# Eight cores, decoder layer with a mixture of experts: the last sum of the experts made by identity products on TensorE, and a new order of the work of the last stages

## The chip, the cores and the metric

The kernel runs on all 8 cores of one Trainium2 chip. Each core computes 2 of the 16 batch elements ("images" below, b = 0 and 1) and no core exchanges data with another. The time is that of the slowest core on the device, in microseconds (us). Engines are named as in the profile: PE (TensorE), PEld (its weight loads), DVE (VectorE), ACT (ScalarE), POOL (GpSimd), SP (SyncE, which here issues the DMAs).

## The reference

```python
x = _layernorm(x + _attn(x, x, x, ..., True), ln1_g, ln1_b)             # causal self attention
x = _layernorm(x + _attn(x, encoder_output, encoder_output, ...), ln2_g, ln2_b)   # 1601 context keys
x = _layernorm(x + _moe(x, router_w, router_b, e_w1, e_b1, e_w2, e_b2), ln3_g, ln3_b)

def _moe(x, rw, rb, w1, b1, w2, b2):
    router_weights = jax.nn.softmax(xf @ rw + rb, axis=-1)
    topw, topi = jax.lax.top_k(router_weights, K)                        # K = 2 of E = 8
    topw = jax.nn.softmax(topw, axis=-1)
    combine = jnp.zeros((T, E), xf.dtype).at[jnp.arange(T)[:, None], topi].add(topw)
    h = jax.nn.gelu(jnp.einsum('td,edf->etf', xf, w1) + b1[:, None, :], approximate=False)
    eo = jnp.einsum('etf,efd->etd', h, w2) + b2[:, None, :]
    out = jnp.einsum('etd,te->td', eo, combine)
```

Sizes: 256 tokens per image (two tiles of 128, QT = 2), width D = 128, hidden width FF = 512 (FC = 4 chunks of 128), 8 experts, float32.

## The kernel before

The program is written engine by engine, with semaphores between them. One string, ORDER, names the work steps in one order for the whole core; every engine runs through the same list and does its own part of each step, strictly in that order. So a place in the string sets the order on each engine at once, and also which of the three working banks of PSUM a product gets: each step that needs one takes the next bank in turn, and PE may write it only when the reader of three uses before has emptied it.

The last stages are these. The cross attention of image 1 ends (scores L554, exponentials L909, sums L601). Then come, for each image b and each expert e:

- `hidden`: PE makes the hidden layer in 12 products (L786 to L788: 4 chunks by 3 products of parts, high and low), ACT takes the GELU into `ht` (L839), and the high part `h_hi` is cut by ACT (L935, L942) or, for the first half of some experts, by DVE (L1182). DVE makes the low part `h_lo` of the first half (L1184).
- `hidden_lo`: the same for the second half, with `h_lo` at L1189.
- `expert_out`: PE makes the output in 12 products (L801 to L803), the second six of which wait for the second half of `h_lo`. DVE adds the bias, multiplies by the routing weight and writes `scaled` (L1199; `acc` for expert 0), and POOL adds it into `acc` (L1345). The three are called e0.3 and so on below, for expert 3 of image 0.

The routing of image 1 (`route`, steps 0 to 9, L969 on DVE; steps 1 and 7 are powers on POOL, L1338) runs between the experts of image 0. It ends in `r_comb` (L1167), which PE transposes (`comb_t`, L774), DVE copies, and SP spreads through DRAM to all partitions.

At the end of each image stand `sum_t` (PE transposes `acc` back to tokens by rows, L663; DVE adds the residual `x2r` and writes `y_e`, L1206), `stat3` (mean and variance, L1026 and L1030, then the subtraction L1215), `rstd3` (on POOL, L1249 and L1251), `apply3` (L1221) and `out` (the DMA, L518).

```python
                elif name == "sum_t":
                    wait_full(dve, op)
                    ...
                    tt(y["e"][:], bank(op)[:, 0:QT * D].rearrange("p (q d) -> p q d", d=D), x2r[b][:], ALU.add
                       ).then_inc(emptied(op), 1)
```

Of the kernel before, what the change touches and what calls it, by code (L numbers as in the profile page):

```python
# [24 lines left out]
ALU = mybir.AluOpType  # L25
# [7 lines left out]
P = 128  # L33
# [126 lines left out]
msuxxu2xsmxsumsumxsxxxums22st22uuussxxu222ssu2uu22222sussux2suyxxwxxsusususxxxxxxuxwsyuuwu233h3333h3hhh3j3wh33  # L160
3hjjhh3h3h33h33jjhch3h3jhhj3jhhhhhooojhjhjhhhhcjhjhhjhjjooooooo
# [39 lines left out]
def decoder_layer(nc, a, out):  # L201
    with ExitStack() as ctx:
# [77 lines left out]
        def pair_of(name, shape, dt=F32):  # L280
            return [(f"{name}{n}", shape, dt) for n in range(2)]
# [13 lines left out]
                     *pair_of("scaled", [P, S]), *pair_of("comb_rows", [P, E, S]),  # L295
                     *[(f"w{n}_{part}", [P, E, FF], F32R) for n in (1, 2) for part in ("hi", "lo")])
        ht, h_hi, h_lo, x2_hi, x2_lo, acc, scaled, comb_rows = (late[2 * n:2 * n + 2] for n in range(8))
        w1_hi, w1_lo, w2_hi, w2_lo = late[16:]
# [224 lines left out]
        def _(pe):  # L523
# [142 lines left out]
            for op in PLAN:  # L666
# [138 lines left out]
                elif name == "sum_t":  # L805
                    pe.wait_ge(added, (E - 1) * (b + 1))
                    transposed(op, [acc[b][:, qt * P:(qt + 1) * P] for qt in range(QT)])
# [137 lines left out]
        def _(dve):  # L945
# [77 lines left out]
            def stats(z, b):  # L1023

                for qt in range(QT):
                    nc.vector.bn_stats(bst[z][:, b, qt, :], y[z][:, qt, :]).then_inc(y_stat[z], 1)  # L1026
# [5 lines left out]
            for op in PLAN:  # L1032
# [83 lines left out]
                elif name == "stat":  # L1116
                    stats(side, b)
# [73 lines left out]
                elif name == "expert_out":  # L1191
# [218 lines left out]
```

## Time and profile before

| | us |
|---|---|
| median of 3 runs | 296.72 (296.48 to 296.86) |
| the profiled execution's own time | 296.99 |
| its span on the slowest core (core 7) | 295.4 |
| spans of the eight cores | 290.9 to 295.4 |
| PE busy, share of the span | 261.1 (88%) |
| DVE | 225.0 (76%) |
| ACT | 202.3 (68%) |
| POOL | 118.5 (40%) |

The span runs from the first to the last instruction of a core, and the execution's own time is 1.6 us longer than the longest span. Busy times are shares over the whole program. The change touches only the part from about 220 us on, so that part has to be read by itself.

### The profile page before, as it was taken

How to read it: one execution, taken by the hardware profiler on the slowest of the kernel's cores; microseconds unless marked ns; L12 is line 12 of the kernel's file. 1: busy time of each engine (PE TensorE's matmuls, PEld its weight loads, DVE VectorE, ACT ScalarE, POOL GpSimd, SP SyncE). 2: the span in 40 equal slices, each digit the busy share in tenths (PEclk: the TensorE clock that was granted, in tenths of full speed). 3: DMA queues.
4: the chain of work that ended last, by engine and by line, in shares of the span. 5: the costliest groups of instructions: out<-in, count | busy, mean ns of one | idle time of the engine just before them, and what ended most of it. 6: DMA issues, size and time to landing. Idle time of an engine off the chain costs nothing.

```text
span 295.4 us, 8584 instructions; the slowest of 8 cores (290.9 to 295.4 us)
## 1 busy us (share of the span) xinstructions
PE 261.1 (88%) x2701; PEld 143.8 (49%) x2701; DVE 225.0 (76%) x465; ACT 202.3 (68%) x305; POOL 118.5 (40%) x191
## 2 busy tenths in 40 slices
PE   7688897888899889999999998999989889989980
PEld 4553445533242434444343433334332579979970
DVE  1765556678767899898899999988916578898983
ACT  3336764656346667788787986989999777967730
POOL 8016441319580011300101088767185559432342
PEclk9999999999558999999999999999999999999995
DMA  6931124302817850000000022313100240004001
GB/s 161 243 119 55 55 62 89 83 0 70 169 14 163 199 132 2 1 2 3 3 0 2 2 74 86 94 53 99 34 0 3 82 135 3 0 2 143 4 0 36
DMA packets 12778, 18.33 MB, mean 62 GB/s; under 512 B 2992, under 2 KB 6976, under 8 KB 12736
## 3 DMA queue, kind: packets, MB, share of 16 engines
q1 hardware_dynamic: 12592, 17.63, 23.5%
q8 instruction: 24, 0.39, 0.6%
q10 hardware_dynamic: 144, 0.16, 0.3%
q14 instruction: 18, 0.15, 0.2%
HBM read 15.05 MB, written 2.74 MB: 60 GB/s over the span
## 4 chain that ended last, share of the span: by engine, by line
PE 62%; issue 12%; DVE 11%; ACT 6%; DMA 3%; POOL 3%; SPq 1%; DVEq 1%; POOLq 0%; ACTq 0%
PE ps L601 17%; PE ps L639 12%; PE ps L554 8%; DMA xT<-in_xt 3%; ACT pt L909 3%; DVE m_raw_c L1072 3%; PE ps L663 3%; PE ps L721 2%; PE ps L656 2%; PE ps L713 2%; PE ps L801 2%; PE ps L803 1%; PE ps L787 1%; PE ps L786 1%; PE ps L802 1%
## 5 line engine op out<-in xcount | busy, mean ns | idle before, releaser
L909 ACT ACTIVATE pt<-ps 128x1024 f32<-128x1024 f32 (+1 forms) x120 | 115.4, 996 | 27.5 <-PE ps L601 11.9
L1072 DVE TENSOR_REDUCE m_raw_c<-ps 128x1 f32<-128x512 f32 x192 | 121.1, 684 | 16.4 <-PE ps L639 13.8
L601 PE MATMUL ps<-pt,vc 128*9 128x256 f32 (+1 forms) x832 | 61.1, 384 | 0.6 <-ACT pt L909 0.4
L639 PE MATMUL ps<-kx,qx 64*128 64x512 bf16 x192 | 52.7, 397 | 5.4 <-DVE m_raw_c L1072 1.7
L554 PE MATMUL ps<-qx,kx 64*128 64x256 bf16 (+1 forms) x416 | 41.2, 275 | 2.3 <-ACT pt L909 1.6
L1298 POOL TENSOR_TENSOR m_top<-mx,one 128x8 bf16<-128x8 f32 x16 | 3.3, 208 | 87.5 <-DVE mx L1092 59.4
L639 PEld LDWEIGHTS ps<-kx,qx 64*128 64x128 bf16 x192 | 15.1, 94 | 39.7 <-issue 36.6
L839 ACT ACTIVATE ht<-ps,wc 128x256 f32<-128x256 f32 x64 | 25.8, 472 | 5.7 <-PE ps L788 5.3
L554 PEld LDWEIGHTS ps<-qx,kx 64*128 64x128 bf16 (+1 forms) x416 | 17.8, 95 | 21.2 <-issue 17.8
L601 PEld LDWEIGHTS ps<-pt,vc 128*9 128x9 f32 (+1 forms) x832 | 14.7, 89 | 24.2 <-issue 19.9
L1243 POOL TENSOR_TENSOR w_hi<-stage,one 128x512 fp32r<-128x512 f32 x16 | 17.1, 1068 | 12.4 <-PE ps L601 9.3
L1245 POOL TENSOR_TENSOR w_lo<-stage,w_hi 128x512 fp32r<-128x512 f32 x16 | 20.7, 1295 | 2.3
L801 PE MATMUL ps<-h_hi,w_lo 128*128 128x256 f32 x64 | 18.7, 292 | 0.9 <-DVE scaled L1199 0.4
L786 PE MATMUL ps<-x_hi,w_lo 128*128 128x256 f32 x64 | 18.3, 287 | 0.0
L1345 POOL TENSOR_TENSOR acc<-acc,scaled 128x256 f32<-128x256 f32 x14 | 12.5, 893 | 14.4 <-DVE scaled L1199 13.7
L787 PE MATMUL ps<-x_lo,w_hi 128*128 128x256 f32 x64 | 18.1, 283 | 0.0
L788 PE MATMUL ps<-x_hi,w_hi 128*128 128x256 f32 x64 | 18.1, 283 | 0.0
L802 PE MATMUL ps<-h_lo,w_hi 128*128 128x256 f32 x64 | 18.1, 282 | 0.0
L803 PE MATMUL ps<-h_hi,w_hi 128*128 128x256 f32 x64 | 18.1, 282 | 0.0
L1184 DVE TENSOR_TENSOR h_lo<-ht,h_hi 128x512 fp32r<-128x512 f32 x16 | 12.7, 794 | 1.6 <-ACT h_hi L935 0.4
L1060 DVE TENSOR_REDUCE mx<-ps 128x4 f32<-128x512 f32 x16 | 10.3, 686 | 4.7 <-PE ps L625 4.6
L801 PEld LDWEIGHTS ps<-h_hi,w_lo 128*128 128x128 f32 x64 | 12.2, 190 | 2.2 <-issue 2.1
(176 smaller groups left out, 429.5 us busy)
## 6 DMA issues: line engine op xcount, KB each, us to landing
stage<-in_w SPq DMA_DIRECT2D x16, 256.0 KB, 2.8
kx<-ck_scr SPq DMA_DIRECT2D x16, 150.1 KB
ck_scr<-k_part SPq DMA_DIRECT2D x18, 128.0 KB, 5.0
comb_rows<-comb_scr SPq DMA_DIRECT2D x8, 256.0 KB, 3.7
kx<-ck_scr SPq DMA_DIRECT2D x16, 100.1 KB
ctx_t<-in_ctx SPq DMA_DIRECT2D x6, 256.0 KB, 9.7
kx<-ck_scr SPq DMA_DIRECT2D x16, 50.0 KB
rows<-in_rows SPq DMA_DIRECT2D x1, 512.0 KB, 9.7
```

The lines of the kernel that those rows point to most:

```text
L554: last = mm(dst[0:r, hd, j * S:(j + 1) * S], kv[own, 2 * hg + j, kt * P:kt * P + r], qx[b][own, 2 * hg + j, :], start=True, stop=True)
L601: last = mm(o_ps[32 * h:32 * h + VC, q0:S], v[0:r, kt, hg * HPG + h, :], p[0:r, hd, j * nq:(j + 1) * nq], start=(kt == 0), stop=(kt == per ...
L639: last = mm(bank(op, hd), qx[b][own, 2 * g + j, qt * P:(qt + 1) * P], kx[b][own, 2 * g + j, c * BANK:(c + 1) * BANK], start=True, stop=True)
L786: mm(dst, w1_lo[:, i, fs], x2_hi[b][:], start=True, stop=False)
L787: mm(dst, w1_hi[:, i, fs], x2_lo[b][:], start=False, stop=False)
L801: mm(dst, w2_lo[:, i, fs], h, start=(f == 0), stop=False)
L802: mm(dst, w2_hi[:, i, fs], l, start=False, stop=False)
L803: last = mm(dst, w2_hi[:, i, fs], h, start=False, stop=(f == FC - 1))
L839: last = av(ht[m % 2][:, f, :], src, ACT.Gelu, bias=cols[:, c:c + 1])
L909: av(pt[k % PT][0:r, :, 0:w], slot_banks(n)[0:r, :, 0:w], ACT.Exp, scale=SCALE).then_inc(exped, 1)
L1072: rmax(raw[:, c:c + 1], bank(op, hd), AX.X).then_inc(emptied(op, hd), 1)
L1245: tt(lo, x, hi.bitcast(F32), ALU.subtract).then_inc(done, 1)
```

## The change

The work before the last part of the cross attention stays as it is, up to the 603rd of 723 steps. Three things change behind it.

First, the last expert of each image is no longer added into `acc` by POOL. DVE writes it to a tile of its own, `scaled_last`. Second, `sum_t` on PE makes five float32 products into one bank, in place of two transposes: identity by `x2r` (the residual, both token tiles at once), `acc` by identity for each tile, and `scaled_last` by identity for each tile. The first three wait for the sum of experts 0 to 6, and the last two for `scaled_last`. DVE takes the statistics and the subtraction directly from PSUM, and its addition of the residual is gone. Third, the rest of ORDER is written anew.

```diff
-msuxxu2xsmxsumsumxsxxxums22st22uuussxxu222ssu2uu22222sussux2suyxxwxxsusususxxxxxxuxwsyuuwu233h3333h3hhh3j3wh33
-3hjjhh3h3h33h33jjhch3h3jhhj3jhhhhhooojhjhjhhhhcjhjhhjhjjooooooo
+msuxxu2xsmxsumsumxsxxxums22st22uuussxxu222ssu2uu2222xss22wuysuxsxxxxxusxxwwxxususuxssuuuu233yh333h33hhh3jh333w
+3hhjjhh3h3h3jhc333ch3h3jhjhhj3hhhjhhhhjjhhjhjhhjhhjjhoojoooooooo
...
                 elif name == "sum_t":
-                    pe.wait_ge(added, (E - 1) * (b + 1))
-                    transposed(op, [acc[b][:, qt * P:(qt + 1) * P] for qt in range(QT)])
+                    pe.wait_ge(xr_made["c"], b + 1)
+                    pe.wait_ge(added, (E - 2) * (b + 1))
+                    dst = [bank(op)[:, qt * D:(qt + 1) * D] for qt in range(QT)]
+                    mm(bank(op)[:, 0:QT * D], ident[:], x2r[b][:].rearrange("p q d -> p (q d)"), start=True, stop=False)
+                    for qt in range(QT):
+                        mm(dst[qt], acc[b][:, qt * P:(qt + 1) * P], ident[:], start=False, stop=False)
+                    wait_out(pe, ("expert_out", "e", b, E - 1))
+                    for qt in range(QT):
+                        last = mm(dst[qt], scaled_last[b][:, qt * P:(qt + 1) * P], ident[:], start=False, stop=(qt == QT - 1))
+                    last.then_inc(full(op), 1)
...
-                    if i:
-
-                        at_least(dve, added, b * (E - 1) + max(i - 2, 0))
-                    dst = acc[b][:] if i == 0 else scaled[i % 2][:]
+                    if 0 < i < E - 1:
+                        at_least(dve, added, b * (E - 2) + max(i - 2, 0))
+                    dst = acc[b][:] if i == 0 else scaled_last[b][:] if i == E - 1 else scaled[i % 2][:]
...
-                elif name == "sum_t":
-                    wait_full(dve, op)
-                    dve.wait_ge(xr_made["c"], b + 1)
+                elif name == "stat3":
+                    total = ("sum_t", "e", b, 0)
+                    v = bank(total)[:, 0:QT * D].rearrange("p (q d) -> p q d", d=D)
+                    wait_full(dve, total)
+                    stats("e", b, v)
                     if b > 0:
                         dve.wait_ge(fin_made, QT * b)
-                    tt(y["e"][:], bank(op)[:, 0:QT * D].rearrange("p (q d) -> p q d", d=D), x2r[b][:], ALU.add
-                       ).then_inc(emptied(op), 1)
-                    wait_out(dve, op)
-                elif name == "stat3":
-
-                    stats("e", b)
...
-                    for qt in range(QT):
-                        stt(y["e"][:, qt, :], y["e"][:, qt, :], mv["e"][:, b, qt, 0:1], rows[:, ROW["ln3_g"], :],
-                            ALU.subtract, ALU.mult).then_inc(xn_made["e"], 1)
+                    for qt, done in enumerate((xn_made["e"], emptied(total))):
+                        stt(y["e"][:, qt, :], v[:, qt, :], mv["e"][:, b, qt, 0:1], rows[:, ROW["ln3_g"], :],
+                            ALU.subtract, ALU.mult).then_inc(done, 1)
...
-                elif name == "expert_out" and i:
-                    n = b * (E - 1) + i
+                elif name == "expert_out" and 0 < i < E - 1:
+                    n = b * (E - 2) + i
```

The line numbers of the changed kernel lie up to 8 above those of before: L1184, L1189, L1199 and L969 are L1192, L1197, L1206 and L977 there.

The first place is DVE from the end of the routing's step 5 to the output of e0.5. Before:

```order
L969 TENSOR_TENSOR r_hot<-iota,r_best 128x16
L969 TENSOR_TENSOR r_tw<-r_best 128x2
L1199 SCALAR_TENSOR_TENSOR scaled<-ps,wc,comb_rows 128x256 x2
L1184 TENSOR_TENSOR h_lo<-ht,h_hi 128x512
L1189 TENSOR_TENSOR h_lo<-ht,h_hi 128x512
L969 TENSOR_SCALAR r_tw<-r_tw 128x2
L969 RECIPROCAL r_tw<-r_tw 128x2
L969 TENSOR_TENSOR r_tw<-r_tw 128x2
L1184 TENSOR_TENSOR h_lo<-ht,h_hi 128x512
L969 TENSOR_TENSOR r_hot<-r_hot,r_tw 128x16 x2
L1167 TENSOR_TENSOR r_comb<-r_hot 128x16
L1199 SCALAR_TENSOR_TENSOR scaled<-ps,wc,comb_rows 128x256
```

The same place of the changed kernel:

```order
L977 TENSOR_TENSOR r_hot<-iota,r_best 128x16
L977 TENSOR_TENSOR r_tw<-r_best 128x2
L1192 TENSOR_TENSOR h_lo<-ht,h_hi 128x512
L977 TENSOR_SCALAR r_tw<-r_tw 128x2
L977 RECIPROCAL r_tw<-r_tw 128x2
L977 TENSOR_TENSOR r_tw<-r_tw 128x2
L1197 TENSOR_TENSOR h_lo<-ht,h_hi 128x512
L977 TENSOR_TENSOR r_hot<-r_hot,r_tw 128x16 x2
L1175 TENSOR_TENSOR r_comb<-r_hot 128x16
L1206 SCALAR_TENSOR_TENSOR scaled<-ps,wc,comb_rows 128x256
L1192 TENSOR_TENSOR h_lo<-ht,h_hi 128x512
L1206 SCALAR_TENSOR_TENSOR scaled<-ps,wc,comb_rows 128x256
```

The output of e0.3 has moved ahead of the part shown, that of e0.4 and the first `h_lo` of e0.7 behind `r_comb`, and the second `h_lo` of e0.6 between the two routing steps.

The second place is PE around `comb_t` of image 1 (the L801 to L803 ahead of it are the last products of e0.6). Before:

```order
L803 MATMUL ps<-h_hi,w_hi 128x256
L774 MATMUL ps<-ident,r_comb 8x128 x2
L801 MATMUL ps<-h_hi,w_lo 128x256
L802 MATMUL ps<-h_lo,w_hi 128x256
L803 MATMUL ps<-h_hi,w_hi 128x256
```

The same place of the changed kernel:

```order
L803 MATMUL ps<-h_hi,w_hi 128x256
L774 MATMUL ps<-ident,r_comb 8x128 x2
L786 MATMUL ps<-x_hi,w_lo 128x256
L787 MATMUL ps<-x_lo,w_hi 128x256
L788 MATMUL ps<-x_hi,w_hi 128x256
```

The hidden layer of e1.1 now stands between `comb_t` and the output of e0.7; before it came behind that output.

The third place is the end of DVE's program, from the output of e1.5 on. Before:

```order
L1199 SCALAR_TENSOR_TENSOR scaled<-ps,wc,comb_rows 128x256
L1189 TENSOR_TENSOR h_lo<-ht,h_hi 128x512
L1199 SCALAR_TENSOR_TENSOR scaled<-ps,wc,comb_rows 128x256 x2
L1221 SCALAR_TENSOR_TENSOR fin<-y_e,rstd_e,rows 128x128 x2
L1206 TENSOR_TENSOR y_e<-ps,x2r 128x256
L1026 BN_STATS bst_e<-y_e 128x6 x2
```

The same place of the changed kernel:

```order
L1206 SCALAR_TENSOR_TENSOR scaled<-ps,wc,comb_rows 128x256 x2
L1197 TENSOR_TENSOR h_lo<-ht,h_hi 128x512
L1034 BN_STATS bst_e<-ps 128x6 x2
L1036 MEMSET held 128x1
L1038 BN_AGGR mv_e<-bst_e 128x2 x2
L1218 SCALAR_TENSOR_TENSOR y_e<-ps,mv_e,rows 128x128 x2
L1206 SCALAR_TENSOR_TENSOR scaled_last<-ps,wc,comb_rows 128x256
L1225 SCALAR_TENSOR_TENSOR fin<-y_e,rstd_e,rows 128x128 x2
L1034 BN_STATS bst_e<-ps 128x6 x2
```

The output of e1.6 has moved ahead of the last `h_lo`, and the statistics of image 0, which stood ahead of the output of e1.0, stand ahead of the output of e1.7. On PE `sum_t` of image 0 has moved in the same way, from ahead of the products of e1.0 to between those of e1.6 and e1.7. Apart from what is shown, PE has the products of e0.4 and e0.6's hidden layer exchanged (and likewise at four places of image 1), and two of its score groups near 222 and 229 us stand one group of sums earlier. ACT's and SP's orders are unchanged. On POOL the addition of e0.3 stands ahead of the routing's second power, not behind it.

## Rows read from the trace of the kernel before

**Rows 1.** Busy us of the engines by stretch, then clock and DMA.

```profile
core 7: us, PE busy (x) PEld busy (x) DVE busy (x) ACT busy (x) POOL busy (x), PEclk, DMA share, GB/s
262.00:284.00 22.00, 21.61 (x179) 21.29 (x178) 19.87 (x40) 15.44 (x36) 7.44 (x9) 1.00 0.16 50
289.00:290.00 1.00, 0.41 (x2) 0.20 (x2) 0.31 (x1) 0.00 (x0) 0.00 (x0) 0.70 0.46 131
```

**Rows 2.** Instructions of PE, 259 to 268 us: start, duration, instruction, idle before.

```profile
260.55 0.28 PE L803 MATMUL ps<-h_hi,w_hi 128*128 128x256 f32 x1
261.77 0.38 PE L774 MATMUL ps<-ident,r_comb 128*8 128x128 f32 x2 [0.94 <-DVE r_comb L1167]
262.54 0.35 PE L801 MATMUL ps<-h_hi,w_lo 128*128 128x256 f32 x1 [0.39 <-DVE scaled L1199]
...
264.03 0.28 PE L786 MATMUL ps<-x_hi,w_lo 128*128 128x256 f32 x1
...
266.79 0.28 PE L788 MATMUL ps<-x_hi,w_hi 128*128 128x256 f32 x1
...
267.31 0.36 PE L801 MATMUL ps<-h_hi,w_lo 128*128 128x256 f32 x1
```

**Rows 3.** Instructions of DVE, 257 to 263 us.

```profile
257.35 1.24 DVE L1184 TENSOR_TENSOR h_lo<-ht,h_hi 128x512 fp32r<-128x512 f32 x1
258.51 1.22 DVE L1189 TENSOR_TENSOR h_lo<-ht,h_hi 128x512 fp32r<-128x512 f32 x1
...
260.29 0.69 DVE L1184 TENSOR_TENSOR h_lo<-ht,h_hi 128x512 fp32r<-128x512 f32 x1
...
261.45 0.17 DVE L1167 TENSOR_TENSOR r_comb<-r_hot 128x16 f32<-128x16 f32 x1
261.69 0.48 DVE L1199 SCALAR_TENSOR_TENSOR scaled<-ps,wc,comb_rows 128x256 f32<-128x256 f32 x1
262.09 0.68 DVE L1189 TENSOR_TENSOR h_lo<-ht,h_hi 128x512 fp32r<-128x512 f32 x1
```

**Rows 4.** Instructions of POOL, 256 to 260 us.

```profile
256.62 0.71 POOL L1338 TENSOR_TENSOR r_tw<-euler,r_tw 128x2 f32<-128x2 f32 x1 [3.81 <-DVE r_tw L969]
257.30 1.88 POOL L1345 TENSOR_TENSOR acc<-acc,scaled 128x256 f32<-128x256 f32 x2
```

**Rows 5.** The tail, instructions of PE, DVE and POOL.

```profile
284.53 0.28 PE L803 MATMUL ps<-h_hi,w_hi 128*128 128x256 f32 x1
285.12 0.35 PE L801 MATMUL ps<-h_hi,w_lo 128*128 128x256 f32 x1 [0.30 <-DVE h_lo L1184]
...
286.78 0.28 PE L803 MATMUL ps<-h_hi,w_hi 128*128 128x256 f32 x1
287.30 0.48 DVE L1199 SCALAR_TENSOR_TENSOR scaled<-ps,wc,comb_rows 128x256 f32<-128x256 f32 x1 [0.94 <-PE ps L803]
...
287.99 0.90 POOL L1345 TENSOR_TENSOR acc<-acc,scaled 128x256 f32<-128x256 f32 x1 [0.57 <-DVE scaled L1199]
...
289.03 0.41 PE L663 MATMUL ps<-ident,acc 128*128 128x128 f32 x2 [1.97 <-POOL acc L1345]
289.69 0.42 DVE L1206 TENSOR_TENSOR y_e<-ps,x2r 128x256 f32<-128x256 f32 x1 [1.38 <-PE ps L663]
290.21 0.48 DVE L1026 BATCH_NORM_STATS2 bst_e<-y_e 128x6 f32<-128x128 f32 x2
```

**Rows 6.** Two float32 products of 128 columns (four records), and what follows.

```profile
235.49 0.68 PE L754 MATMUL ps<-wc,o_t_c 128*128 128x128 f32 x4 [0.72 <-ACT o_t_c L920]
235.92 0.36 PE L786 MATMUL ps<-x_hi,w_lo 128*128 128x256 f32 x1
...
236.41 0.42 DVE L1113 TENSOR_TENSOR y_c<-ps,xr 128x256 f32<-128x256 f32 x1 [0.25 <-PE ps L754]
```

**Rows 7.** The last sums of PE at the attention's end.

```profile
229.35 1.20 PE L601 MATMUL ps<-pt,vc 128*9 128x256 f32 x16
230.81 0.62 PE L601 MATMUL ps<-pt,vc 65*9 65x256 f32 x8 [0.26 <-ACT pt L909]
```

More of the change, by code:

```diff
@@ L159 @@
 muumssmuumuumss2tmswwwmxusmusmu2sxxxsmuusmwwyusxxmusmsxxxumx2xxmussmxuxuwmsusmutxxumysxxxwsmwwuumss2umsusmusu2
-msuxxu2xsmxsumsumxsxxxums22st22uuussxxu222ssu2uu22222sussux2suyxxwxxsusususxxxxxxuxwsyuuwu233h3333h3hhh3j3wh33
-3hjjhh3h3h33h33jjhch3h3jhhj3jhhhhhooojhjhjhhhhcjhjhhjhjjooooooo
+msuxxu2xsmxsumsumxsxxxums22st22uuussxxu222ssu2uu2222xss22wuysuxsxxxxxusxxwwxxususuxssuuuu233yh333h33hhh3jh333w
+3hjjhh3h3h3jhc333ch3h3jhjhhj3hhhjhhhhjjhhjhjhhjhhjjhoojoooooooo
 """
@@ L294, in decoder_layer @@
                      *pair_of("x2_hi", [P, S], F32R), *pair_of("x2_lo", [P, S], F32R), *pair_of("acc", [P, S]),
-                     *pair_of("scaled", [P, S]), *pair_of("comb_rows", [P, E, S]),
+                     *pair_of("scaled", [P, S]), *pair_of("scaled_last", [P, S]), *pair_of("comb_rows", [P, E, S]),
                      *[(f"w{n}_{part}", [P, E, FF], F32R) for n in (1, 2) for part in ("hi", "lo")])
-        ht, h_hi, h_lo, x2_hi, x2_lo, acc, scaled, comb_rows = (late[2 * n:2 * n + 2] for n in range(8))
-        w1_hi, w1_lo, w2_hi, w2_lo = late[16:]
+        ht, h_hi, h_lo, x2_hi, x2_lo, acc, scaled, scaled_last, comb_rows = (late[2 * n:2 * n + 2] for n in range(9))
+        w1_hi, w1_lo, w2_hi, w2_lo = late[18:]
         def scratch(name, shape, dt=BF16):
@@ L1021, in cut_qk, with stats @@
                 part2_of(op, rq, 0, S)
-            def stats(z, b):
+            def stats(z, b, v):
                 for qt in range(QT):
-                    nc.vector.bn_stats(bst[z][:, b, qt, :], y[z][:, qt, :]).then_inc(y_stat[z], 1)
+                    nc.vector.bn_stats(bst[z][:, b, qt, :], v[:, qt, :]).then_inc(y_stat[z], 1)
                 dve.wait_ge(y_stat[z], QT * (b + 1))
@@ L1116, in _ @@
                 elif name == "stat":
-                    stats(side, b)
+                    stats(side, b, y[side])
                 elif name == "apply":
```

5 lines of the change are left out of this document (3 added, 2 removed).

## The prediction, made before the changed kernel ran

> **What bounds the kernel now.** I read the busy times by stretch first, since the change touches only what comes after about 220 us. From 262 to 284 us PE is busy for 21.61 of 22 us and DVE for 19.87, while ACT has 15.44 and POOL 7.44 [rows 1]. So between these times PE sets the pace, with DVE close behind, and a product row follows the one before at every 0.12 us (from 264.03 to 266.79 us there are 24 rows, so 23 steps of 0.12) [rows 2]. One expert is 24 products, 2.88 us.
>
> Then I looked for the places where PE does not have this pace. In the instruction list of PE there is one large one before the tail: e0.6's last product starts at 260.55, the transpose of the routing only at 261.77, because it waited for `r_comb`, and e0.7's first product at 262.54, because the bank had to be emptied by `scaled` of e0.5 [rows 2]. On DVE `r_comb` is made at 261.45 to 261.62 and that `scaled` at 261.69 to 262.17 [rows 3]. DVE has no pause ahead of them: it is simply behind, and its two `h_lo` at 257.35 and 258.51 take 1.24 and 1.22 us where those at 260.29 and 262.09 take 0.69 and 0.68 [rows 3], while POOL has its two additions from 257.30 to 259.18 [rows 4]. So at this place DVE's order decides.
>
> The third view is the chain that ended last, in the tail. After e1.6's last product starts at 284.53, e1.7 waits for its `h_lo` until 285.12, its last product starts at 286.78, and from there nothing overlaps: `scaled` at 287.30, POOL's addition at 287.99, two transposes at 289.03, the residual at 289.69, and the statistics at 290.21 [rows 5]. From e1.6's last product to the statistics it is 290.21 - 284.53 = 5.68 us. What comes after the statistics is the same in both kernels.
>
> **Part 1, the order around `comb_t`.** In the changed order `r_comb` has less ahead of it on DVE. The `scaled` of e0.4 goes behind it (a step of 262.09 - 261.69 = 0.40 us) and so does the first `h_lo` of e0.7 (a step of about 0.6 from its 0.69) [rows 3]. The `scaled` of e0.3 only moves further ahead. The two POOL additions that ran beside the slow `h_lo` are moved apart, e0.3's ahead of the power and e0.4's behind `r_comb`, which may give back 1.24 + 1.22 - 2 x 0.69 = 1.08 us [rows 3, 4]. Against this, step 8 of the routing now stands with only one `h_lo` (0.6) between it and step 6, and the power takes 0.71 on POOL [rows 4] plus about 0.15 to and from it, so DVE stands for some 0.3 us. The sum is -0.4 - 0.6 - 1.1 + 0.3 = -1.8, with everything gained, so `r_comb` comes near 259.8 and is no longer what `comb_t` waits for. What is late next is the bank: `comb_t` uses that of e0.4, whose `scaled` follows `r_comb`, so it is free near 260.6. With 0.15 for the handover `comb_t` starts about 260.75.
>
> Behind `comb_t` stands the hidden layer of e1.1, whose inputs are ready (it needs only the GELU of e0.7). It takes 12 x 0.12 = 1.44 us. In the kernel before PE had e0.7's output there and had to wait for DVE. Now e0.7's output starts at about 260.75 + 0.25 + 1.44 = 262.45, when `scaled` of e0.5 and both `h_lo` of e0.7 should be done (262.17 and 262.77 even in the trace of before, the latter needed 0.7 us after the start) [rows 2, 3]. It ends 1.44 us later, near 263.95. In the kernel before, this state, e0.7's output and e1.1's hidden layer both done, is reached at 264.03 + 1.44 = 265.47 [rows 2]. I take **-1.5 us**.
>
> The bounds: if `comb_t` stays at 261.77, e1.1 ends at 261.77 + 0.25 + 1.44 = 263.46 and e0.7 at 264.90, a gain of 0.5. All pauses of PE gone would be (261.77 - 260.55 - 0.12) + (262.54 - 261.77 - 0.25) = 1.6, and 2.0 if e0.6 comes earlier too.
>
> The instructions are the same in number, apart from POOL's additions (14 to 12) and DVE's two `y_e`. The other exchanges in the order (a hidden layer ahead of an output) cost nothing as long as PE is the bound: the banks' readers and the GELUs have whole experts of time. ACT has the same order, and 6.6 us of idle in 22 [rows 1].
>
> **Part 2, `sum_t` of image 0 leaves the middle.** From 266.79 to 267.31 PE takes 0.52 us where a step is 0.12 [rows 2]. This pause of **-0.4 us** goes, on an engine that is the bound. The statistics of image 0 leave DVE's middle too, about 2 us there, which only gives DVE room.
>
> **Part 3, the tail.** I count from T, the start of e1.6's last product. PE now does `sum_t` of image 0 there. Two products of 128 columns are four records and take 235.92 - 235.49 = 0.43 us [rows 6], so `acc` and `scaled_last` cost 0.43 each. The identity by `x2r` is one product of 256 columns, for which the trace has no row. By columns it is again 0.43 (the lower bound is two steps of 0.12, 0.24). Together 1.29 us. In the kernel before PE stood idle here for 285.12 - 284.53 - 0.12 = 0.47 us and for 0.2 between e1.7's halves, so the cover is 0.67 and about 0.6 comes on top. e1.7's last product starts at T + 0.12 + 1.29 + 1.32 = T + 2.73, with 0.1 for restarts T + 2.8 (before T + 2.25). `scaled` of e1.6 now stands ahead of the last `h_lo`, and that `h_lo` falls beside POOL's additions, which could cost up to 1.24 - 0.69 = 0.55 [rows 3]. PE needs it about 0.5 us later than it would be done otherwise, so this may bring a short wait, which I put at 0.1.
>
> `scaled_last` follows after 287.30 - 286.78 = 0.52 and takes 0.48 [rows 5]: T + 3.4 to T + 3.9. DVE has the statistics of image 0 ahead of it. They start 0.5 after `sum_t`, T + 1.9, and take to about T + 3.5 (before, statistics to the end of the subtraction are 1.7 us), so they just fit. Meanwhile PE does `x2r` and `acc` of image 1, 0.86 us, which end by T + 3.8, hidden. POOL's sum of experts 0 to 6 is done by then. The last two products start at T + 4.05 and the statistics follow their start as the residual follows the projection, by 236.41 - 235.49 = 0.92 [rows 6]: T + 4.97. Against 5.68 that is **-0.7 us**. In the same count the removed chain was POOL's addition with both handovers (289.03 - 287.78 = 1.25), the transposes and their handover (0.66) and the residual (0.52), 2.43 in all, and the new one is 0.15 + 0.92, so 1.36 is removed and 0.65 given back in front.
>
> The clock is full to 289 us and falls within 289 to 290, after PE had stopped at 287 and taken up only the transposes (mean 0.70) [rows 1]. In the changed kernel PE works to the end with pauses of a few tenths, so I price its products at full clock.
>
> A rule speaks against Part 3. The row shows two records for a float32 product against one for a transpose [rows 5, 6]. The Trainium skill ("TensorE: Matmul & The Clock Gate", Terms) says that the transpose mode is four times as fast for float32. By that rule two products would cost as four pairs of transposes, 0.86 us where the row has 0.43, and the tail would gain 0.3 instead of 0.7.
>
> **The attention's end** has two pairs exchanged. One group of sums (8 records, 16 of them 1.20 us) comes behind the last scores, so three groups, about 1.7 us, stand between those and the last sums at 230.81, where two stood with 0.26 idle [rows 7]. That costs 0 to 0.25, and the other exchange may give 0.15. I take 0.
>
> **Sum.** -1.5 - 0.4 - 0.7 = -2.6 us, from the profiled execution's 296.99 to 294.4. That execution lay 0.27 above the median, so against 296.72 I predict **294.1 us**.
>
> **The rivals.** (a) The forecast, gain 1.9 to 3.4, 293.3 to 294.8: 0.57. (b) DVE stays the bound at `comb_t`: its place in the order is better, but `h_lo` stays at 1.2 beside other additions, as POOL's work is only moved. Gain of Part 1 at 0.3 to 0.5, total 1.5, 295.2: 0.17. The trace speaks for it by DVE's 19.87 of 22 us [rows 1], against it that e1.1 now fills the pause. (c) The tail gains nothing: the last `h_lo` loses its 0.55 beside POOL and the statistics of image 0 push `scaled_last` back by some tenths. Total 1.7 to 1.9, 294.9: 0.08. (f) A float32 product takes as long as four transposes, not two, so that every pair is 0.86 instead of 0.43. The last pair adds 0.4 at the end, total 2.2, 294.5: 0.05; the four records of [rows 6] speak against it. This is what the skill's rule above comes to.
> (d) The change does nothing measurable: `comb_t` waits as before, the first exchange costs 0.25, and the tail is even. Only Part 2 is left, 296.5: 0.07.
> (e) Slower: DVE, in order, stands at routing step 8 for POOL's power, with `h_lo` of e0.6 behind it and PE behind that. If POOL still has two additions ahead (1.88) [rows 4], the wait is 0.3 + 1.9 = 2.2, PE's whole stream moves by it, and with Part 1's gain gone too the total is 2.2 - 0.4 - 0.7 = +1.1, 297.8. It decides from a wait of about 1.1 with nothing gained in Part 1. Against it: the additions of e0.1 and e0.2 are long done, and only e0.3's stands ahead. 0.06.
>
> **The numbers.** A difference of under 0.2% (0.6 us) can't be told from none here. Cases (a), (b), (c) and (f) are faster, 0.87; (d) same, 0.07; (e) slower, 0.06. The range takes in (a), (b) and (c) with the bounds of Part 1 (0.5 to 2.0) and of the tail (0.3 to 1.1): 293.1 to 295.6.
>
> **What would show it.** Right: L774 starts before 261 us, with no pause of over 0.3 on PE between 260 and the end of e1.6; e1.6's last product starts near 282.6; from there to the last statistics 5.0 us; the `h_lo` of e0.6 at 0.7. Wrong: a DVE wait of over 0.5 for POOL ahead of L977 near 258; PE pauses ahead of e0.6's second half or e1.0; DVE busy without a pause up to `scaled_last`.

## The result and the profile after

The changed kernel ran at a median of 294.04 us (293.08 to 295.27, 10 runs), the kernel before, on the same chip, at 296.97 us. The ratio is 0.9898, 95% interval 0.9867 to 0.9928. One execution of before, at 305.07 us, was in a slower state of the chip, and ratios leave such executions out, here and below. In a second comparison on another occasion (after_again below) the same two kernels gave 0.9945, interval 0.9918 to 0.9972. The predicted 294.1 us was met, but the first ratio is more than the traces account for, as follows.

The profiled execution took 294.92 us with a span of 293.4 us on its slowest core, which is core 4 here and was core 7 before. The slowest core is one at a mean granted clock of 0.970 (0.961 before), and the cores of a kernel differ by over 4 us (289.0 to 293.4 us here, 290.9 to 295.4 before). At the start of the group of 24 sums of attention near 220 us, ahead of everything that the change touches, the cores of both kernels already lie between 215.6 and 220.3 us. Behind that point the stretches of all eight cores agree to a few hundredths of a microsecond, apart from a few single cores (in the trace of before core 1 has a tail of 5.93). So the comparison is made stretch by stretch. The figures are medians of the eight cores, to about 0.01 us.

| stretch, us | before | changed | difference |
|---|---|---|---|
| A: start of those 24 sums to the first hidden product | 12.62 | 12.95 | +0.33 |
| B: to the first product of e1.2's hidden layer | 32.62 | 31.68 | -0.94 |
| C: to e1.6's last product | 19.05 | 18.60 | -0.45 |
| D: to the last statistics | 5.69 | 4.98 | -0.71 |
| E: to the last `fin` | 2.40 | 2.30 | -0.10 |
| sum | | | -1.87 |

On 296.7 us this is a ratio of 0.9937. It lies inside the interval of the second comparison and just outside that of the first. The cores with the highest mean clock say the same: cores 0 and 6 of before (0.993 and 0.994) reach the 24 sums at 215.6 and 215.8 us and have spans of 290.9 and 291.0, and cores 1 and 6 of the changed kernel (0.997) reach them at 215.6 and 215.7 and have spans of 289.0. So where no clock was lost ahead of the change, the two kernels reach it at the same time, and the spans differ by 1.9 to 2.0 us.

The busy times by stretch answer to [rows 1].

```profile
core 4: us, PE busy (x) PEld busy (x) DVE busy (x) ACT busy (x) POOL busy (x), PEclk, DMA share, GB/s
262.00:284.00 22.00, 22.00 (x184) 21.95 (x184) 19.68 (x35) 15.71 (x36) 6.67 (x7) 1.00 0.16 50
284.00:288.00 4.00, 3.93 (x31) 3.53 (x29) 3.44 (x12) 0.00 (x0) 2.62 (x4) 1.00 0.00 0
```

PE has no pause left in the middle, and works through the tail at full clock up to 288 us.

PE's list around the transpose of the routing answers to [rows 2]. Its times are to be set 0.14 us back for the comparison, since the first hidden product starts at 233.02 here and at 232.88 there.

```profile
259.36 0.28 PE L803 MATMUL ps<-h_hi,w_hi 128*128 128x256 f32 x1
260.31 0.36 PE L801 MATMUL ps<-h_hi,w_lo 128*128 128x256 f32 x1 [0.67 <-DVE h_lo L1197]
...
260.97 0.28 PE L803 MATMUL ps<-h_hi,w_hi 128*128 128x256 f32 x1
261.61 0.38 PE L774 MATMUL ps<-ident,r_comb 128*8 128x128 f32 x2 [0.36 <-DVE scaled L1206]
261.74 0.36 PE L786 MATMUL ps<-x_hi,w_lo 128*128 128x256 f32 x1
...
264.69 0.28 PE L786 MATMUL ps<-x_hi,w_lo 128*128 128x256 f32 x1
```

Behind the transpose the hidden layer of e1.1 and the output of e0.7 run without a pause to 264.69. In front of it stand two: 0.67 us inside e0.6 for the second `h_lo`, and 0.36 for the bank that `scaled` of e0.4 empties. DVE and POOL show where the first comes from. They answer to [rows 3] and [rows 4].

```profile
255.31 1.00 POOL L1349 TENSOR_TENSOR acc<-acc,scaled 128x256 f32<-128x256 f32 x1 [2.33 <-DVE scaled L1206]
257.39 0.69 DVE L1192 TENSOR_TENSOR h_lo<-ht,h_hi 128x512 fp32r<-128x512 f32 x1
257.59 1.06 POOL L1342 TENSOR_TENSOR r_tw<-euler,r_tw 128x2 f32<-128x2 f32 x1 [1.27 <-DVE r_tw L977]
258.82 0.17 DVE L977 TENSOR_SCALAR r_tw<-r_tw 128x2 f32<-128x2 f32 x1 [0.74 <-POOL r_tw L1342]
259.47 0.69 DVE L1197 TENSOR_TENSOR h_lo<-ht,h_hi 128x512 fp32r<-128x512 f32 x1
260.63 0.17 DVE L1175 TENSOR_TENSOR r_comb<-r_hot 128x16 f32<-128x16 f32 x1
260.87 0.48 DVE L1206 SCALAR_TENSOR_TENSOR scaled<-ps,wc,comb_rows 128x256 f32<-128x256 f32 x1
```

Both `h_lo` of e0.6 take 0.69 us where they took 1.24 and 1.22. But DVE stands for 0.74 us in front of step 8, which waits for the power on POOL, and the second `h_lo` waits behind it. The power took 1.06 us where it took 0.71 before, which is 0.35 of the 0.74. The difference goes with what DVE runs beside it. In the changed order the first `h_lo` of e0.6, which reads two tiles in SBUF, starts 0.20 us ahead of the power. Before, `scaled` stood there, which reads its product from PSUM. All eight cores of before, sum_only and image1_only, which have the old order, show 0.71, and all eight cores of every kernel with the new one show 1.06.

The tail answers to [rows 5].

```profile
283.29 0.28 PE L803 MATMUL ps<-h_hi,w_hi 128*128 128x256 f32 x1
283.42 0.59 PE L809 MATMUL ps<-x2r,ident 128*128 128x256 f32 x2
283.85 0.61 PE L811 MATMUL ps<-ident,acc 128*128 128x128 f32 x4
284.29 0.61 PE L814 MATMUL ps<-ident,scaled_last 128*128 128x128 f32 x4
284.65 0.36 PE L801 MATMUL ps<-h_hi,w_lo 128*128 128x256 f32 x1
...
286.26 0.28 PE L803 MATMUL ps<-h_hi,w_hi 128*128 128x256 f32 x1
...
286.87 0.47 DVE L1206 SCALAR_TENSOR_TENSOR scaled_last<-ps,wc,comb_rows 128x256 f32<-128x256 f32 x1
287.49 0.68 PE L814 MATMUL ps<-ident,scaled_last 128*128 128x128 f32 x4
287.66 0.61 DVE L1225 SCALAR_TENSOR_TENSOR fin<-y_e,rstd_e,rows 128x128 f32<-128x128 f32 x2 [0.32 <-POOL rstd_e L1255]
288.27 0.49 DVE L1034 BATCH_NORM_STATS2 bst_e<-ps 128x6 f32<-128x128 f32 x2
```

The three groups of products of image 0 follow each other at 0.43, 0.44 and 0.36 us. The last statistics start 288.27 - 283.29 = 4.98 us after e1.6's last product.

Behind the statistics, in stretch E, the subtraction on DVE now reads the sum from PSUM, and before it read `y_e` and a row of constants, both in SBUF. POOL's power beside it, the reciprocal root, takes 0.70 us in place of 0.87. First before, then the changed kernel:

```profile
291.26 0.61 DVE L1215 SCALAR_TENSOR_TENSOR y_e<-y_e,mv_e,rows 128x128 f32<-128x128 f32 x2 [0.17 <-DVE mv_e L1030]
291.56 0.87 POOL L1251 TENSOR_TENSOR rstd_e<-ve_e,half 128x2 f32<-128x2 f32 x1
...
289.26 0.61 DVE L1218 SCALAR_TENSOR_TENSOR y_e<-ps,mv_e,rows 128x128 f32<-128x128 f32 x2
289.63 0.70 POOL L1255 TENSOR_TENSOR rstd_e<-ve_e,half 128x2 f32<-128x2 f32 x1
```

The stretch A, at the attention's end, lost 0.33 us, and ACT shows how. It answers to [rows 7].

```profile
225.61 3.81 ACT L917 ACTIVATE pt<-ps 128x1024 f32<-128x1024 f32 x4
229.78 1.02 ACT L917 ACTIVATE pt<-ps 65x1024 f32<-65x1024 f32 x1 [0.37 <-PE ps L601]
```

The last exponential waited for sums, not for its scores: it needs one of three tiles `pt`, which a group of sums must have read before.

### The profile page after: what moved, and what is told of

It is laid out like the page before. It is cut to its first block, busy times and chain, and to the rows that moved or that the text cites. A ratio compares the mean times of both kernels' runs of the same rounds, so it can differ in the third digit from the quotient of the medians.

```text
span 293.4 us, 8608 instructions; the slowest of 8 cores (289.0 to 293.4 us)
## 1 busy us (share of the span) xinstructions
PE 262.3 (89%) x2717; PEld 146.6 (50%) x2717; DVE 223.9 (76%) x463; ACT 202.2 (69%) x305; POOL 117.7 (40%) x189
## 4 chain that ended last, share of the span: by engine, by line
PE 63%; DVE 13%; issue 12%; ACT 6%; POOL 3%; DVEq 1%; POOLq 0%; ACTq 0%
PE ps L601 18%; PE ps L639 12%; PE ps L554 8%; DVE m_raw_c L1080 3%; ACT pt L917 3%; PE ps L663 2%; PE ps L656 2%; PE ps L721 2%; PE ps L713 2%; PE ps L739 1%; PE ps L527 1%; PE ps L787 1%; PE ps L786 1%; PE ps L788 1%; PE ps L803 1%
## 5 line engine op out<-in xcount | busy, mean ns | idle before, releaser
L1349 POOL TENSOR_TENSOR acc<-acc,scaled 128x256 f32<-128x256 f32 x12 | 11.8, 986 | 21.0 <-DVE scaled L1206 20.6
L801 PE MATMUL ps<-h_hi,w_lo 128*128 128x256 f32 x64 | 18.6, 290 | 0.7 <-DVE h_lo L1197 0.7
L803 PE MATMUL ps<-h_hi,w_hi 128*128 128x256 f32 x64 | 18.1, 282 | 0.0
L1192 DVE TENSOR_TENSOR h_lo<-ht,h_hi 128x512 fp32r<-128x512 f32 x16 | 12.5, 784 | 1.6 <-ACT h_hi L943 0.4
L950 ACT CAST h_hi<-ht 128x512 fp32r<-128x512 f32 x16 | 9.9, 621 | 5.1 <-PE ps L803 3.5
```

Of the source, the lines that this page charges most:

```text
L801: mm(dst, w2_lo[:, i, fs], h, start=(f == 0), stop=False)
L803: last = mm(dst, w2_hi[:, i, fs], h, start=False, stop=(f == FC - 1))
```

## The experiments

Each kernel was timed in five rounds against the kernel before, in three groups on three chips: order_only, sum_only, route_late and sums_back, then image1_only, after_again, hlo_first and improved, then improved2. The stretches of their traces are those of the table above. Most intervals of the changed kernel and its variants overlap, so what one exchange is worth is read from the stretches and not from the ratios.

| kernel | A | B | C | D | E | sum against before | ratio from it | measured ratio (interval) |
|---|---|---|---|---|---|---|---|---|
| changed | 12.95 | 31.68 | 18.60 | 4.98 | 2.30 | -1.87 | 0.994 | 0.9898 (0.9867 to 0.9928), again 0.9945 (0.9918 to 0.9972) |
| order_only | 12.95 | 31.68 | 18.60 | 8.01 | 2.39 | +1.25 | 1.004 | 1.0041 (1.0009 to 1.0073) |
| sum_only | 12.62 | 32.61 | 20.94 | 4.44 | 2.31 | +0.54 | 1.002 | 1.0032 (0.9998 to 1.0066) |
| image1_only | 12.62 | 32.62 | 19.06 | 4.77 | 2.31 | -1.00 | 0.997 | 0.9963 (0.9932 to 0.9994) |
| route_late | 12.95 | 31.23 | 18.60 | 4.98 | 2.30 | -2.32 | 0.992 | 0.9921 (0.9891 to 0.9951) |
| sums_back | 12.42 | 31.67 | 18.60 | 4.98 | 2.30 | -2.41 | 0.992 | 0.9920 (0.9888 to 0.9951) |
| hlo_first | 12.95 | 31.67 | 18.60 | 4.90 | 2.30 | -1.96 | 0.993 | 0.9914 (0.9879 to 0.9949) |
| improved | 12.43 | 30.75 | 18.60 | 4.87 | 2.30 | -3.43 | 0.988 | 0.9882 (0.9850 to 0.9914) |
| improved2 | 12.43 | 31.09 | 18.60 | 4.90 | 2.30 | -3.06 | 0.990 | 0.9901 (0.9866 to 0.9935) |

**Order alone (order_only).** The kernel before, with the order string of the changed kernel. Its second line begins with `3hjj`, as here; the diff in the section on the change shows it with one `h` too many.

```diff
-msuxxu2xsmxsumsumxsxxxums22st22uuussxxu222ssu2uu22222sussux2suyxxwxxsusususxxxxxxuxwsyuuwu233h3333h3hhh3j3wh33
-3hjjhh3h3h33h33jjhch3h3jhhj3jhhhhhooojhjhjhhhhcjhjhhjhjjooooooo
+msuxxu2xsmxsumsumxsxxxums22st22uuussxxu222ssu2uu2222xss22wuysuxsxxxxxusxxwwxxususuxssuuuu233yh333h33hhh3jh333w
+3hjjhh3h3h3jhc333ch3h3jhjhhj3hhhjhhhhjjhhjhjhhjhhjjhoojoooooooo
```

> The kernel before with the new order string alone (sum_t stays two transposes, POOL still adds the last expert, DVE still adds the residual). My theory, by stretches of the slowest core's trace: the attention's end stays 0.3 us longer than before (as in the changed kernel), the stretch from the first hidden product to e1.2's hidden layer gains 0.9, the one to e1.6's last product 0.5, but the tail loses, because the statistics of image 0 and its residual (about 2.2 us on DVE) now stand ahead of the scaling of e1.7, and POOL's addition, the transposes and the residual (2.43 us) still follow it: from e1.6's last product to the last statistics about 7.2 us where before has 5.68. Total against before: +0.3 - 0.9 - 0.5 + 1.5 = +0.4 us, ratio 1.001. The rival theory, that the new order is what made the kernel faster and the new sum a small part, expects 1.5 to 2 us less than before, ratio 0.994.

Measured: 1.0041, slower than before, so the rival is out. Stretches A, B and C are those of the changed kernel to a hundredth, and the tail is 8.01 us, 0.8 more than I had expected. The slowest core's tail shows why:

```profile
288.12 0.48 DVE L1199 SCALAR_TENSOR_TENSOR scaled<-ps,wc,comb_rows 128x256 f32<-128x256 f32 x1
288.81 0.72 POOL L1345 TENSOR_TENSOR acc<-acc,scaled 128x256 f32<-128x256 f32 x1 [2.11 <-DVE scaled L1199]
289.67 0.41 PE L663 MATMUL ps<-ident,acc 128*128 128x128 f32 x2 [2.47 <-POOL acc L1345]
289.83 0.71 POOL L1251 TENSOR_TENSOR rstd_e<-ve_e,half 128x2 f32<-128x2 f32 x1
290.71 0.62 DVE L1221 SCALAR_TENSOR_TENSOR fin<-y_e,rstd_e,rows 128x128 f32<-128x128 f32 x2 [2.10 <-POOL rstd_e L1251]
291.43 0.42 DVE L1206 TENSOR_TENSOR y_e<-ps,x2r 128x256 f32<-128x256 f32 x1
```

POOL makes image 0's reciprocal root only behind the last addition, and DVE, in order, waits for it with `fin` of image 0 ahead of the last residual. I had not counted that wait.

**Sum alone (sum_only).** The changed kernel with the order string of before (the same diff the other way round).

> The changed kernel with the order string of before (five identity products, sums of experts 0 to 6 by POOL, statistics from PSUM). My theory: sum_t of image 0 stands again in the stretch that PE bounds and costs 1.29 us there in place of the 0.40 of the transposes, so that stretch is 0.9 us longer than before; the tail gains 0.8 (from e1.6's last product to the last statistics about 4.9 us instead of 5.68, set by POOL's sum of experts 0 to 6, which ends only after e1.7's last product). Total against before about 0 (-0.2 to +0.3), ratio 1.000. The rival theory, that the shorter tail is what made the kernel faster, expects 0.7 to 1 us less than before, ratio 0.997.

Measured: 1.0032, with an interval from no difference to 0.7% slower. The tail gained more than expected (4.44 us), but stretch C lost 1.89 and not 0.9. The products' 0.9 is there, and the rest is one pause (the step of 273.00 - 271.92 = 1.08 where it is 0.12 otherwise), which I had not foreseen:

```profile
271.92 0.28 PE L803 MATMUL ps<-h_hi,w_hi 128*128 128x256 f32 x1
273.00 0.35 PE L801 MATMUL ps<-h_hi,w_lo 128*128 128x256 f32 x1 [0.81 <-DVE y_e L1218]
```

The sum's bank used to be emptied by the first reader (the residual). Now it is held until the subtraction behind the statistics has read it, and an expert's output that comes three uses later waits.

So neither the whole order nor both new sums are faster by themselves, and the two together are, by 1.87 us. They need each other: the order puts `sum_t` of image 0 and its statistics into the tail, where PE and DVE have idle time, and that is only affordable without POOL's last addition, the transposes and the residual behind them.

**Sum for image 1 alone (image1_only).** The changed kernel with the order string of before, and with image 0 summed in the old way (POOL adds its last expert again).

```diff
+                    pe.wait_ge(added, (E - 1) + (E - 2) * b)
+                    if b == 0:
+                        transposed(op, [acc[b][:, qt * P:(qt + 1) * P] for qt in range(QT)])
+                        continue
                     pe.wait_ge(xr_made["c"], b + 1)
-                    pe.wait_ge(added, (E - 2) * (b + 1))
...
+                    own = b == 1 and i == E - 1
...
+                    if b == 0:
+                        dve.wait_ge(xr_made["c"], b + 1)
+                        tt(y["e"][:], v, x2r[b][:], ALU.add).then_inc(emptied(total), 1)
+                        wait_out(dve, total)
+                        v = y["e"]
```

> The order string of before, and the new sum by identity products for image 1 alone: image 0 keeps its two transposes, POOL's addition of its last expert and DVE's addition of the residual. My theory, that the new sum is worth something only at the very end and costs where PE is the bound: the stretch from e1.2's hidden layer to e1.6's last product is 19.05 us as before (20.94 with both images' sums new in this order), the tail to the last statistics 4.44 us (5.69 before). Total -1.3 us against before, ratio 0.9955. The rival, that the 1.9 us lost with the order of before came from something other than the products and their bank (the addition left out on POOL, or the wait for the tile of the last expert), expects part of that loss to stay.

Measured: C is back at 19.06, so the whole loss of 1.9 came from image 0's sum in the middle. The tail is 4.77, which is 0.3 more than expected: e1.7's last product starts 2.22 us after e1.6's here, and 1.98 after it in sum_only. Why is not shown. The ratio is 0.9963. The new sum is worth 1.0 us where it is used at the end only.

**route_late.** The changed kernel, on DVE the second `h_lo` of e0.6 ahead of the routing's step 8.

```diff
-3hjjhh3h3h3jhc333ch3h3jhjhhj3hhhjhhhhjjhhjhjhhjhhjjhoojoooooooo
+3hjjhh3h3h3jhc333chh33jhjhhj3hhhjhhhhjjhhjhjhhjhhjjhoojoooooooo
```

> The changed kernel with one exchange in the order: on DVE the second h_lo of e0.6 stands ahead of the routing's step 8, which waits for POOL's power, and not behind it. My theory, that this wait (0.74 us) with the h_lo behind it is why the middle gained 0.9 us and not the 1.5 forecast: PE's pause of 0.95 us inside e0.6 is gone, the transpose of the routing starts about 0.6 us earlier, and the stretch from the first hidden product to e1.2's hidden layer is 0.6 us shorter than in the changed kernel (31.05 instead of 31.67 us). The rival, that DVE has so much work there that it only shifts, expects the pause to move to the transpose and at most 0.2 us.

Measured: B is 31.23 us, 0.45 less than in the changed kernel, where I expected 0.6 and the rival at most 0.2. The pause inside e0.6 is gone. Part of it came back one step later:

```profile
259.18 0.28 PE L803 MATMUL ps<-h_hi,w_hi 128*128 128x256 f32 x1
260.27 0.38 PE L774 MATMUL ps<-ident,r_comb 128*8 128x128 f32 x2 [0.81 <-DVE scaled L1206]
```

**sums_back.** The changed kernel with sums 48 ahead of the last scores, as before.

```diff
-...xxwwxxususuxssuuuu233yh333h33hhh3jh333w
+...xxwwxxususuxsusuuu233yh333h33hhh3jh333w
```

> The changed kernel with the group of sums 48 back ahead of the last scores, as before. My theory: in the changed kernel the last exponential waited 0.37 us for that group, because only three tiles hold exponentials and it has to be read out first; here the wait is gone and the stretch from the 24 sums near 220 us to the first hidden product is 12.6 us, as before, in place of 12.95. Total 0.3 us less than the changed kernel. The rival, that the late last scores (they waited for an exponential) were the reason, expects no change, since they wait for the same exponential either way.

Measured: A is 12.42 us. The wait for the tile is gone (0.53 less than the changed kernel), and 0.2 us less than before remain, which falls to the other exchange near 222 us (no run has it alone). The scores start at 228.88 and the last sums at 230.66 here:

```profile
228.88 0.41 PE L554 MATMUL ps<-qx,kx 64*65 64x256 bf16 x4
229.22 1.20 PE L601 MATMUL ps<-pt,vc 128*9 128x256 f32 x16
230.66 0.62 PE L601 MATMUL ps<-pt,vc 65*9 65x256 f32 x8 [0.24 <-ACT pt L917]
```

**The changed kernel again (after_again).** The same kernel once more, beside the others of the second group.

> The changed kernel once more, unchanged, as the measure of the others of this group. The stretches that differ between the traces add up to -1.9 us against before, ratio 0.994, where the first comparison gave 0.990 (0.987 to 0.993). My theory, that the rest of that first figure lies in the part of the program that both kernels share and is no effect of the change, expects a ratio near 0.994 here. The rival, that the change makes the shared part faster too, expects 0.990 again.

Measured: 0.9945 (0.9918 to 0.9972), with the stretches of the first trace to a hundredth or two. That fits the 0.994 of the sum of stretches and not the rival's 0.990, which lies outside.

**hlo_first.** The changed kernel with the last `h_lo` of e1.7 ahead of the scaling of e1.5 and e1.6.

```diff
-...jjhhjhjhhjhhjjhoojoooooooo
+...jjhhjhjhhjhhhjjoojoooooooo
```

> The changed kernel with the last h_lo of e1.7 on DVE ahead of the scaling of e1.5 and e1.6, not behind them. My theory, that this h_lo is slow (1.17 us in place of 0.69) because POOL's addition runs beside it, and that POOL's sum of experts 0 to 6 is nearly as late as PE: the h_lo takes 0.69, e1.7's second half starts 0.2 us earlier, but POOL's additions end 0.4 us later, PE's residual product waits for them, and the tail from e1.6's last product to the last statistics is 5.0 to 5.2 us, no better than the changed kernel's 4.98. The rival, that e1.7's late second half is what sets the tail, expects 4.75.

Measured: 4.90 us, between the two theories. The `h_lo` starts ahead of POOL's additions and takes 0.68; in the changed kernel it started 0.11 us after them and took 1.17. First DVE and POOL of the changed kernel, then DVE, POOL and PE of hlo_first:

```profile
284.17 1.87 POOL L1349 TENSOR_TENSOR acc<-acc,scaled 128x256 f32<-128x256 f32 x2 [1.68 <-DVE scaled L1206]
284.28 1.17 DVE L1197 TENSOR_TENSOR h_lo<-ht,h_hi 128x512 fp32r<-128x512 f32 x1
```

```profile
283.18 0.68 DVE L1197 TENSOR_TENSOR h_lo<-ht,h_hi 128x512 fp32r<-128x512 f32 x1
284.46 1.62 POOL L1349 TENSOR_TENSOR acc<-acc,scaled 128x256 f32<-128x256 f32 x2 [2.28 <-DVE scaled L1206]
286.23 0.67 PE L809 MATMUL ps<-x2r,ident 128*128 128x256 f32 x2
```

PE's last `x2r` product now follows POOL at 286.23, 3.23 us after e1.6's last product, where the changed kernel has it at 3.09, behind e1.7. So POOL and e1.7 limit the tail nearly alike. The Trainium skill ("SBUF — State Buffer", Who interferes with whom) says that a VectorE instruction with two inputs in SBUF and a GpSimd instruction that reads SBUF contend, and that the order of issue decides who is blocked. These rows agree with the first (1.17 us beside POOL, 0.68 without). For the second the changed kernel has a place where the `h_lo` starts ahead of a POOL addition: the `h_lo` keeps its 0.68, and the addition takes 0.99 where one without a DVE instruction of this kind beside it takes 0.74.

```profile
281.21 0.68 DVE L1197 TENSOR_TENSOR h_lo<-ht,h_hi 128x512 fp32r<-128x512 f32 x1
281.50 0.99 POOL L1349 TENSOR_TENSOR acc<-acc,scaled 128x256 f32<-128x256 f32 x1 [1.69 <-DVE scaled L1206]
276.40 0.74 POOL L1349 TENSOR_TENSOR acc<-acc,scaled 128x256 f32<-128x256 f32 x1 [1.75 <-DVE scaled L1206]
```

**improved.** The changed kernel with three exchanges in its order.

```diff
-...ususuxssuuuu233yh333h33hhh3jh333w
-3hjjhh3h3h3jhc333ch3h3jhjhhj3hhhjhhhhjjhhjhjhhjhhjjhoojoooooooo
+...ususuxsusuuu233yh333h33hhh3jh333w
+3hjjhh3h3h3jhc333chh33jhjhhjhh3hjhhhhjjhhjhjhhjhhjjhoojoooooooo
```

> The changed kernel with three exchanges in its order: sums 48 ahead of the last scores, the second h_lo of e0.6 ahead of the routing's step 8, and the transpose of the routing behind e1.1's hidden layer instead of ahead of it. My theory, that after the second exchange PE waited 1.0 us in front of that transpose for e0.4's bank, and that the hidden layer can fill this wait: attention's end 12.4 us, from the first hidden product to e1.2's hidden layer 30.5 us (31.23 with the second exchange alone), with a wait of some 0.3 left ahead of e0.7's second half; the rest as in the changed kernel. Total 1.7 us less than the changed kernel, 3.5 less than before, ratio 0.988. The rival, that the routing weights of image 1 then come too late for the scaling of e1.0, expects the gain to come back as waits between 268 and 274 us.

Measured: 0.9882 (0.9850 to 0.9914), the lowest ratio of all, and below the changed kernel's interval in the same group (0.9918 to 0.9972). B is 30.75, 0.25 above the expectation, from a wait in front of e0.7's output. The rival has a part: the routing weights come so late that DVE waited for their transfer with e1.0's `acc`, 0.3 us on the slowest core and 1.3 on core 5, and three cores (1, 4 and 5) have a tail of about 5.5 us, two of them C longer by 0.1 and 0.26 too. These were not the slowest ones in this execution.

**improved2.** An attempt without that risk.

```diff
-...ususuxssuuuu233yh333h33hhh3jh333w
-3hjjhh3h3h3jhc333ch3h3jhjhhj3hhhjhhhhjjhhjhjhhjhhjjhoojoooooooo
+...ususuxsusuuu233yh333h33hhh3jh333w
+3hjjhh3h3h3jhc333chhj33hjhhj3hhhjhhhhjjhhjhjhhjhhhjjoojoooooooo
```

> The changed kernel with four exchanges in its order: sums 48 ahead of the last scores, on DVE the second h_lo of e0.6 and the scaling of e0.4 both ahead of the routing's step 8, and the last h_lo of e1.7 ahead of the scaling of e1.5. The transpose of the routing stays ahead of e1.1's hidden layer. My theory, that the transpose waited 1.0 us for the bank of e0.4, which its scaling empties: with that scaling inside DVE's wait for the power the transpose starts about 0.6 us earlier, the routing weights of image 1 arrive 2 us earlier than with the hidden layer moved ahead of the transpose (where DVE waited 0.3 to 1.3 us for them), and the first hidden product to e1.2's hidden layer is 30.6 us (30.75 there), the tail 4.9. Total 3.6 us less than before, ratio 0.988, with no core at a tail of 5.5. The rival, that the wait for the power then falls on r_comb instead, expects 31.2.

Measured: 0.9901. All eight cores have the same tail of 4.9, but B is 31.09 where I expected 30.6. The transpose no longer waits for the bank. It waits for `r_comb`, 0.66 us, as the rival said:

```profile
259.43 0.17 DVE L1175 TENSOR_TENSOR r_comb<-r_hot 128x16 f32<-128x16 f32 x1
259.75 0.38 PE L774 MATMUL ps<-ident,r_comb 128*8 128x128 f32 x2 [0.66 <-DVE r_comb L1175]
```

Its interval and that of improved overlap, so the order between these two rests on the stretches.

## Why the prediction came true, and where it did not

The direction and the time were right (294.1 forecast, 294.04 measured). The sum behind them was not in all its terms: by the traces the change is worth -1.87 us and not -2.6. That the time came out within 0.1 us was luck. In the second comparison the same kernel had a median of 295.11 us, and before 296.74. Of the signs named ahead, two of those for wrong appeared, the DVE wait of over 0.5 us for POOL (0.74) and a pause of PE ahead of e0.6's second half (0.67), and `comb_t` started at 261.61 and not before 261.

- **Part 1, the order around `comb_t`: -1.5 forecast, -0.94 measured, a term mis-sized.** Two of its steps held. The `h_lo` of e0.6, moved away from POOL's additions, went from 1.2 to 0.69 us, and e1.1's hidden layer filled the pause behind the transpose. What was mis-sized is DVE's wait for the power. I had put it at 0.3 with a power of 0.71 us, as in [rows 4], and the wait was 0.74. Of the excess 0.35 is the power itself, which took 1.06 beside the `h_lo` that the new order puts next to it. I had counted what POOL's additions cost the `h_lo`, and not what an `h_lo` costs POOL's power. The routing also reached step 5's end later than I had counted: its `r_place` (255.89), beside POOL's addition of e0.3 (255.31 to 256.31), took 0.45 us where it took 0.18 before. I had then carried the wait only to `r_comb`, and not to the second `h_lo` behind it, so that e0.6, which I had running on, stood for 0.67 us. route_late shows that this exchange is worth 0.45 us. The chain is that of rival (e), DVE behind POOL's power, the `h_lo` behind DVE and PE behind that, but with a wait of 0.74 us, a third of the 2.2 that it priced and below the 1.1 from which it would have decided.
- **Part 2: -0.4 forecast, -0.45 measured.** order_only has the same C, and sum_only, with the sum put back into the middle, loses 1.89.
- **Part 3, the tail: -0.7 forecast, -0.71 measured** (4.97 and 4.98 us). The steps held within 0.2 us: 0.43 for the product of 256 columns, 0.44 and 0.36 for the pairs by `acc` and `scaled_last` (1.23 in all, 1.29 forecast), the `h_lo` at 1.17 beside POOL and a short wait from it, `scaled_last` at T + 3.58 where I had 3.4 (my own terms, 2.8 and 0.52, give 3.3), the last pair at T + 4.20 (4.05), and 0.78 from there to the statistics (0.92). The last two errors cancel, and that part of the match is luck too. The two records of a float32 product were the right price, and the trace after has them again in L809 to L814. By the rule of the Trainium skill ("TensorE: Matmul & The Clock Gate", Terms), that the transpose mode is four times as fast for float32, the statistics would have come at T + 5.4; the 4.98 us measured does not bear it out here.
- **The attention's end: 0 forecast, +0.33 measured, a step that failed.** I had allowed 0 to 0.25 for the three groups of sums behind the last scores, as PE time. The cost came from another resource, the three tiles of exponentials, whose wait I had not looked up. sums_back shows it at 0.53, with 0.2 gained by the other exchange.
- **E: put at nothing, -0.10 measured.** The prediction said that what comes after the statistics is the same in both kernels. It is not, since the subtraction reads PSUM and the power beside it takes 0.70 us in place of 0.87. The experiments separate it: order_only, with the old sum, has 0.86 and E at 2.39, and sum_only and image1_only, with the new sum for image 1 in the old order, have 0.71 and 2.31.
- **The rest, from -1.87 to the first comparison's -2.9, is not shown as an effect of the change.** The second comparison did not repeat it (0.9945, which is -1.6 us), and all stretches that the change touches are in the sum. What differs besides is how long single cores run at the lower clock ahead of 216 us, and that differs between executions of one kernel as well (core 4 of the changed kernel has a mean granted clock of 0.970 in one and of 0.997 in the next).

The rivals: (b), DVE as the bound at `comb_t`, did not hold for `h_lo` but describes what was left of the pause. By the time alone it can't be told from the forecast: its -1.5 us in all is nearer to the -1.87 of the stretches than the forecast's -2.6 is, and Part 1's -0.94 lies halfway between the two. (c), whose total of 1.7 to 1.9 the sum of the stretches meets, is out by its mechanism, as the tail gained 0.71; a tail without gain is what order_only shows with the transposes kept. (f), four transposes for a float32 product, is out by the 0.44 and 0.36 us of the pairs. (d) is out by the second interval as well.

## What to carry to other kernels

When an engine in order waits for another in the middle of its list, read what stands behind the waiting instruction, and put there what somebody else waits for: one exchange of two neighbours gave 0.45 us and another 0.53. A cheaper end of a chain and an order that fills the chain's idle time can each be worth nothing or less alone, so that testing one at a time would have rejected both. Look then for the part that pays alone: the new sum used only at the very end gave 1.0 us in the old order. An engine off the critical path, here POOL, has its durations set by what is put beside it, so price an instruction beside its new neighbour. When the first reader of a buffer is taken out, ask who empties the buffer now and who waits for that, and before an instruction is moved ahead of another, look up every resource that the later one frees.

## What the runs showed of the hardware that I had not expected

Behind one fixed point in the program the eight cores agree within 0.05 us over some 60 us (from the first hidden product to the last `fin`, 57.54 to 57.58 us in the changed kernel), apart from a few single ones, while their spans differ by 4 us. Single cores stand out where the granted clock fell inside this part: core 1 of before, whose last transposes took 0.63 us in place of 0.41, and core 4 of sum_only, whose stretch B is 1.5 us longer and whose granted clock is 0.50 from 259.7 to 263.1 us. The rest of the difference comes from before that point and goes with the granted clock (289.0 us at 0.997, 293.4 at 0.970): from 74 to 88 us core 1 of the changed kernel has 1.00, the upper of the two levels (2.4 GHz), and core 4 has 0.51, which is nearly all at the lower one (1.2 GHz). An effect of 0.3 us, which five rounds of timing did not resolve (their intervals are 0.6% wide), can be read from the stretches of a single trace.

The power of two elements on POOL took from 0.69 to 1.07 us, and its place decides which. It is 0.69 to 0.71 alone or beside DVE instructions that read PSUM, 0.86 or 0.87 behind a subtraction with both sources in SBUF, and 1.06 behind an `h_lo`. The trace of before already held a 1.07, near 272.70 us, so the spread could have been seen ahead. The values of 0.99 to 1.07 near 272 us have DVE's cut of `h_hi` beside them too, and no run tells its share apart.
